# Last FFN of an eight-layer transformer kernel: from every expert on every token to 15 sorted slots a step

## The chip, the cores and the metric

The kernel runs on the 8 cores of one Trainium2 chip. Each core takes 4 of the 32 sequences (4 x 256 = 1,024 tokens of 128 features) and holds all weights itself; the cores exchange nothing. The metric is the device time in microseconds (us) of the slowest core.

## The reference

Four transformer layers, each an attention and a feed-forward network (FFN) with a residual and a layer norm behind each. Only the last FFN is touched. It is a mixture of experts (E = 8, F = 256, two experts a token):

```python
gout = x @ Wgate + bgate
topv, topi = jax.lax.top_k(gout, K)            # K = 2
topw = jax.nn.softmax(topv, axis=-1)
combine = jnp.sum(jax.nn.one_hot(topi, E, dtype=x.dtype) * topw[..., None], axis=-2)
x1 = jnp.einsum('bsh,ehf->bsef', x, W1) + b1   # 128 -> 256, every expert
x2 = jnp.einsum('bsh,ehf->bsef', x, W2) + b2
z = x1 * x2
g = jnp.einsum('bsef,efg->bseg', z, Wg) + bg   # 256 -> 256
o = g * jax.nn.sigmoid(g) * (jnp.einsum('bsef,efg->bseg', z, Wl) + bl)
y = jnp.einsum('bsef,efh->bseh', o, W3) + b3   # 256 -> 128
return jnp.einsum('bse,bseh->bsh', combine, y)
```

Then `x = layernorm(x + that)` is the output. Everything is float32.

## The kernel before

The layers are named a0, f0, a1, f1, a2, f2, a3, f3 (a: attention, f: FFN); f3 is the one above. There is no scheduler: each engine's instruction stream is written out by hand in a block of its own (`sp`, `pool`, `act`, `pe`, `dve`), engines wait on semaphores, and each engine works strictly in the order written. A step is TOK = 512 tokens (4 tiles of P = 128), so f3 has STEPS = 2 steps. `banks` is PSUM, 8 banks of 512 columns. `xres` holds the rows of all 1,024 tokens, 128 tokens on the partitions; `xT` is one step of them turned (features on the partitions).

Products are made exact enough with the fast format `fp32r` by splitting each operand into an upper part (a cast to fp32r) and a lower part (the rest). A product is then three matmuls: upper x upper, upper x lower, lower x upper (`split_product`, L1346). Weights stand still (they are loaded) and the 512 turned tokens stream past them. Upper parts of the f3 weights are cast on ScalarE (ACT) during a3 (L753), lower parts are subtracted on GpSimd (POOL, `lower_part`, L628), one of them on VectorE (DVE, L2395).

In f3 the kernel does this for every expert e of a step:

- PE `first(i, e)`: x1 and x2, 12 matmuls of 128x512 in L1346 (a line that other layers use too). ACT adds b1 (L1113), DVE adds b2 and multiplies (L2372), ACT casts the upper part of z (L1117), DVE subtracts the lower (L2376).
- PE `gate` (L1788) and `linear` (L1799): g and the linear branch, 12 matmuls of 128x512 each. ACT takes the sigmoid (L1124), DVE makes o (L2384, L2388).
- PE `down(e)` (L1808): 16 plain f32 matmuls of 128x128; DVE adds `comb[:, t, e] * y` to `r` (L2202).

Routing: PE makes the logits (L1769), DVE the two best of each token in `route` (L2161 to L2190: many operations on 128x32 numbers), ACT a tanh (L1143), from which the shares `comb` follow. Behind the last expert of a step comes `layer_norm` (L1907, L1911, POOL L601 and L603, L1916) and the store of the step's rows (SP, L570).

In a3, POOL multiplies the probabilities by the inverse sums (L698, L701), four groups u a step; in the last step it subtracts lower part 2 between groups 0 and 1, and parts 3 and 5 at the start of f3. SP sends the row maxima of a0 back into `q_p` by DMA once per slot (`max_rows`, L492), with the loads of later layers between them in the same queue (the branches `if g == ...`).

## Time and profile before

| what | value |
|---|---|
| time, median of 3 runs (lowest to highest) | 772.84 us (772.38 to 774.58) |
| the profiled execution's own time | 771.38 us |
| its span on the core shown (core 4, the slowest) | 769.6 us |
| spans of the 8 cores | 765.9 to 769.6 us |
| busy: PE / DVE / ACT / POOL | 87% / 64% / 50% / 30% of the span |
| PE busy and granted clock, 581 us to the end | 173.7 of 189 us, 0.96 of full |

PE is TensorE's matmuls, PEld its weight loads, which lie beside them. A row of the profile gives engine, line of the kernel, operation, output and inputs by their names, shapes, how often (x), busy time and the mean of one in ns; a bracket or an arrow names what the engine had waited for. The granted clock is the share of the full TensorE clock of 2.4 GHz.

### The profile page before, as it was taken

What the parts mean: (1) busy time and instruction counts of PE and PEld (TensorE: products, weight loads), DVE (VectorE), ACT (ScalarE), POOL (GpSimd) and SP (SyncE); (2) the same over time, 40 slices, a digit from 0 to 9 for tenths busy, and PEclk for the clock granted to TensorE, in tenths of its full rate; (3) what the DMA queues carried; (4) which work ended last, traced back from release to release, by engine and by line L of the source; (5) the groups of instructions that cost most, each with busy time, mean ns of one, the idle gap of its engine ahead of it and who ended that gap; (6) DMA issues with size and microseconds to landing.
All of it is one profiled execution on the core that took longest, in us unless ns stands there. A gap on an engine that the chain in (4) does not pass through costs nothing.

```text
span 769.6 us, 10479 instructions; the slowest of 8 cores (765.9 to 769.6 us)
## 1 busy us (share of the span) xinstructions
PE 666.5 (87%) x3756; PEld 477.3 (62%) x3756; DVE 494.6 (64%) x930; ACT 387.1 (50%) x621; POOL 233.4 (30%) x192
## 2 busy tenths in 40 slices
PE   5799889997999877759999999586766999999995
PEld 3566547875666443526775675363535788878884
DVE  5887744234588423586566667797936866687664
ACT  4577785442687535445564456572512523343330
POOL 3156740101000032544672663053785000000000
PEclk9999999998699789988999999697966999999999
DMA  2221100000000072000000001920000000000000
GB/s 63 70 87 30 20 2 1 1 0 1 3 2 3 2 203 37 1 0 1 1 0 1 1 1 42 283 60 1 1 0 1 0 1 1 1 15 1 0 1 14
DMA packets 23493, 18.34 MB, mean 24 GB/s; under 512 B 3801, under 2 KB 22162, under 8 KB 23442
## 3 DMA queue, kind: packets, MB, share of 16 engines
q1 hardware_dynamic: 23442, 17.68, 8.6%
q8 instruction: 30, 0.49, 0.3%
q14 instruction: 21, 0.17, 0.1%
HBM read 17.02 MB, written 0.52 MB: 23 GB/s over the span
## 4 chain that ended last, share of the span: by engine, by line
PE 66%; DVE 16%; ACT 6%; POOL 5%; issue 5%; DMA 0%; SPq 0%; POOLq 0%; DVEq 0%; ACTq 0%
PE banks L1346 14%; PE banks L1379 6%; PE banks L1788 5%; PE banks L1799 5%; PE banks L1626 5%; PE banks L1203 4%; PE banks L1256 4%; PE banks L1808 4%; PE banks L1215 3%; PE banks L1239 2%; POOL early_r L628 2%; ACT early L782 2%; DVE neg_max L1963 2%; DVE max L2317 1%; POOL mid L701 1%
## 5 line engine op out<-in xcount | busy, mean ns | idle before, releaser
L1346 PE MATMUL banks<-xTr,early_r 128*128 128x512 f32 (+1 forms) x368 | 107.1, 411 | 6.7 <-DVE early L2233 6.7
L1963 DVE TENSOR_REDUCE neg_max<-banks 128x4 f32<-128x1024 f32 x64 | 78.3, 1223 | 29.9 <-PE banks L1215 21.5
L691 POOL TENSOR_TENSOR early<-early 128x512 f32<-128x512 f32 (+1 forms) x48 | 71.4, 1511 | 53.7 <-DVE early L2233 30.9
L1346 PEld LDWEIGHTS banks<-xTr,early_r 128*128 128x128 f32 (+1 forms) x368 | 67.9, 189 | 29.0 <-DVE early L2233 7.2
L601 POOL TENSOR_TENSOR rstd<-mv,epsc 128x4 f32<-128x4 f32 x12 | 2.4, 200 | 257.3 <-DVE mv L1911 257.3
L782 ACT ACTIVATE early<-banks 128x1024 f32<-128x1024 f32 x64 | 64.8, 1013 | 5.2 <-PE banks L1239 4.9
L2240 DVE TENSOR_TENSOR early_r<-early,wg_upper 128x512 fp32r<-128x512 f32 (+2 forms) x52 | 43.8, 849 | 35.6 <-ACT wg_upper L1018 35.6
L1113 ACT ACTIVATE mid<-banks,early 128x512 f32<-128x512 f32 x32 | 22.0, 688 | 74.5 <-PE banks L1346 69.7
L1203 PE MATMUL banks<-xT,aug 128*128 128x256 f32 x192 | 56.9, 427 | 3.0 <-ACT xT L746 2.1
L1215 PE MATMUL banks<-k_p,q_p 64*128 64x256 f32 (+1 forms) x256 | 34.8, 351 | 12.9 <-DVE neg_max L1963 10.3
L1203 PEld LDWEIGHTS banks<-xT,aug 128*128 128x128 f32 x192 | 36.6, 210 | 10.4 <-ACT xT L746 2.4
L1346 PE MATMUL banks<-xTr,w_upper 128*128 128x512 f32 x128 | 42.4, 413 | 0.7 <-DVE mid L2388 0.7
L1215 PEld LDWEIGHTS banks<-k_p,q_p 64*128 64x128 f32 (+1 forms) x256 | 21.1, 201 | 34.8 <-issue 16.2
L1379 PE MATMUL banks<-early_r,w_upper 128*128 128x512 f32 x128 | 41.7, 400 | 0.1
L2233 DVE TENSOR_TENSOR early<-banks,early 128x512 f32<-128x512 f32 (+2 forms) x52 | 35.5, 683 | 5.1 <-PE banks L1346 5.0
L1009 ACT ACTIVATE early<-banks 128x512 f32<-128x512 f32 (+2 forms) x52 | 31.0, 597 | 13.0 <-PE banks L1346 10.7
L609 POOL TENSOR_TENSOR rstd<-mv,epsc 128x2 f32<-128x2 f32 x8 | 1.7, 214 | 114.8 <-DVE mv L1992 114.8
L1256 PE MATMUL banks<-early 128*32 128x256 f32 x512 | 36.5, 405 | 0.0
L1705 PE MATMUL banks<-mid,ident 128*128 128x256 f32 x128 | 30.9, 396 | 6.3 <-ACT mid L1089 6.3
L1239 PE MATMUL banks<-q_p,k_p 64*128 64x256 f32 (+1 forms) x256 | 31.2, 322 | 4.6 <-ACT early L782 4.0
L2388 DVE SCALAR_TENSOR_TENSOR mid<-banks,early,mid 128x512 f32<-128x512 f32 x32 | 24.0, 751 | 14.8 <-PE banks L1799 12.6
L1124 ACT ACTIVATE mid<-banks,early 128x512 f32<-128x512 f32 x32 | 21.9, 687 | 23.1 <-PE banks L1788 23.1
(274 smaller groups left out, 1573.3 us busy)
## 6 DMA issues: line engine op xcount, KB each, us to landing
early<-in_L_ffn_h_wT SPq DMA_DIRECT2D x8, 256.0 KB, 3.2
early<-in_L_ffn_W SPq DMA_DIRECT2D x2, 1024.0 KB
early<-in_L_ffn_Wg SPq DMA_DIRECT2D x2, 1024.0 KB
early<-in_L_ffn_Wl SPq DMA_DIRECT2D x2, 1024.0 KB
mid<-in_L_ffn_Wg SPq DMA_DIRECT2D x1, 1408.0 KB, 8.6
mid<-in_L_ffn_Wu SPq DMA_DIRECT2D x1, 1408.0 KB, 13.6
mid<-in_L_ffn_Wd SPq DMA_DIRECT2D x2, 512.0 KB, 14.7
early<-in_L_ffn_W SPq DMA_DIRECT2D x2, 512.0 KB
```

The lines of the kernel that those rows point to most:

```text
L691: pool.tensor_tensor(h, h, share2[0:n, j % 2, :], op=ALU.mult).then_inc(s["scaled"], 1)
L782: act.activation(pT[g % 2][:, 4 * pair:4 * pair + 4, :], banks[:, 0:2, :].rearrange("p b (k q) -> p (b k) q", k=2), ACT.Exp, scale=float(H ...
L1203: ins = pe.matmul(bk[:, j_ * S:(j_ + 1) * S], aug[:, j_, col, :], xT[:, o:o + S], start=True, stop=True)
L1215: ins = pe.matmul(bank[2 + m][:, q * S:(q + 1) * S], q_p[rows_, col, o + q * P:o + (q + 1) * P], k_p[rows_, col, o:o + S], start=True, sto ...
L1239: ins = pe.matmul(bank[m][:, half * S:(half + 1) * S], k_p[rows_, col, o + half * P:o + (half + 1) * P], q_p[rows_, col, o:o + S], start=T ...
L1256: ins = pe.matmul(bank[4][32 * hh:32 * hh + 32, 0:S], vh[:, b % 2 * 2 + k, HU * j + hh, :], pT[g % 2][:, 2 * hh + k, :], start=(k == 0), s ...
L1346: ins = pe.matmul(to, w[a], x[:, b, :], start=(k == 0), stop=(k == 2))
L1379: ins = pe.matmul(bank[c][:, :], w[a][:, k, c * P:(c + 1) * P], h[part][:, k, :], start=((part, k, a) == (0, 0, 0)), stop=((part, k) == OR ...
L1626: ins = pe.matmul(bank[4][:, :], w[a], h2r[x][b][0:n, c, :], start=(j == 0 and c == 0 and m == 0), stop=(j == E2 and c == 2 and m == 2))
L1788: ins = pe.matmul(bank[2 + c][:, :], WGr[a][f][:, e, c * P:(c + 1) * P], z3r[e % 2][:, b, f, :], start=(f == 0 and n == 0), stop=(f == 1 a ...
L1963: dve.tensor_reduce(neg_max[:, g % 2, :, 2 * pair:2 * pair + 2].rearrange("p q b -> p b q"), banks[:, 2:4, :].rearrange("p b (q n) -> p b ...
L2240: dve.tensor_tensor(h2r[1][b][0:n, c, :], h2[b][0:n, c, :], h2r[0][b][0:n, c, :].bitcast(F32), ALU.subtract)\
```

## The change

Each of the 512 x 2 pairs (token, expert) of a step is given a place in a list sorted by expert, with each expert's part padded up to whole slots of 128 rows: at most 15 slots a step, `SLOTS` = 30 in all. The rows are written to DRAM at their places by indirect DMAs of POOL (`sort`), read back slot by slot (SP, `take_slots`), and each slot is computed with its own expert's weights alone; PE reads the expert's number from SBUF into a register (`choose`) and addresses the weights with it. Now the slot's rows stand still and the weights stream. Results go to DRAM (`keep_y`) and come back by indirect gathers (`gather`); `combine` adds them with their shares. The layout of a slot makes PE turn x, z and o (5 transposes); biases come in as a matmul of a one-hot `sel` with the bias rows. The gate function is a Silu. To place a pair, PE counts pairs per expert (`ranks`) and DVE works out the places (`bases`, `places`) and each slot's expert (`experts`). The lists in DRAM are zeroed once, by two DMAs during a0. In a3, POOL's lower parts 2 and 3 move behind its products.

```diff
+NS = 2 * TOK // P + E3 - 1
+SLOTS = STEPS * NS
+PER = 5
...
+            if g == 11:
+                sp.wait_ge(zeros_ready, 1)
+                for i in range(STEPS):
+                    sp.dma_start(sorted3[i].rearrange("(s p) c -> p s c", p=P),
+                                 max3[:, 0:P].rearrange("p (a c) -> p a c", a=1).broadcast_to([P, NS, P])).then_inc(slots_zeroed, 16)
...
+        def take_slots(i, first, last):
+            if i == 0:
+                sp.wait_ge(*of("b_lower", 2))
+            sp.wait_ge(s["sorted"], 16 * 2 * TPI * (i + 1))
+            for g in range(first, last):
+                if i:
+                    sp.wait_ge(*of("xt_full3", (i - 1) * NS + PER * (g + 1)))
+                sp.dma_start(slots3[:, PER * g:PER * (g + 1), :],
+                             sorted3[i].rearrange("(s p) c -> p s c", p=P)[:, PER * g:PER * (g + 1), :]).then_inc(s[f"landed{g}"], 16)
+        def keep_y(n):
+            i, k = divmod(n, NS)
+            sp.wait_ge(*of("y_evac", n + 1))
+            sp.dma_start(result3[i][k * P:(k + 1) * P, :], y3[:, n % 4, :]).then_inc(s[f"y_stored{n % 4}"], 16)
+        take_slots(0, 0, NS // PER)
+        for n in range(SLOTS):
+            keep_y(n)
+            if n == 9:
+                take_slots(1, 0, 2)
+            if n == 12:
+                take_slots(1, 2, NS // PER)
...
+            def sort(i, t):
...
+                pool.wait_ge(*of("index", i + 1))
+                for k in range(2):
+                    pool.indirect_dma_start(sorted3[i][:, :], bass.IndirectOffsetOnAxis(index[:, i, k, t:t + 1], 0),
+                                            xres[:, i * TPI + t, :], None).then_inc(s["sorted"], 16)
...
+            def gather(i, t):
+                if t == 0:
+                    for q in range(4):
+                        pool.wait_ge(s[f"y_stored{q}"], 16 * kept((i + 1) * NS, q))
...
+                for k in range(2):
+                    pool.indirect_dma_start(yg3[:, k, t, :], None, result3[i][:, :],
+                                            bass.IndirectOffsetOnAxis(index[:, i, k, t:t + 1], 0)).then_inc(s[f"gathered{i}"], 16)
...
+            def select(n):
+                i, k = divmod(n, NS)
+                pool.wait_ge(*of("expert", i + 1))
...
+                if n >= 4:
+                    pool.wait_ge(*of("y_full", n - 3))
+                pool.tensor_scalar(sel3[0:64, n % 4, :], whose_all[i][0:64, k:k + 1].broadcast_to([64, P]), row_id[0:64, :], None,
+                                   ALU.is_equal).then_inc(s["sel"], 1)
...
+            for t in range(TPI):
+                sort(0, t)
+            for n in range(SLOTS):
+                if NS > n >= 8 and n - 8 < TPI:
+                    sort(1, n - 8)
+                if NS + 4 <= n < NS + 4 + TPI:
+                    gather(0, n - NS - 4)
+                if n == NS + 10:
+                    inverse_std(s, 0)
+                select(n)
+            for t in range(TPI):
+                gather(1, t)
...
-                        if i == STEPS - 1 and u == 0:
-                            lower_part(l, 2)
+                    if i == STEPS - 1:
+                        pool.wait_ge(*W(s, "last_p", i, 1, 1))
+                        lower_part(l, 2)
...
+            if l == "a3":
+                lower_part(l, 3)
...
+            for m in range(SLOTS + 2):
+                if m == 0:
+                    take_xT(s, 1)
+                if m < SLOTS:
+                    first_half(m)
+                if m + 2 < SLOTS:
+                    slot_upper(m + 2)
+                if m >= 2:
+                    turned_out(m - 2)
+                if 1 <= m <= SLOTS:
+                    silu(m - 1)
+                if m < SLOTS:
+                    z_upper(m)
+                if m == 3:
+                    tanh(1)
+                if m >= 2:
+                    result(m - 2)
...
+            def ranks(i):
...
+                for t in range(TPI):
+                    to = bank[5][:, 32 + 8 * t:40 + 8 * t]
+                    for b in range(t):
+                        pe.matmul(to, ones, both[:, 8 * b:8 * b + 8], start=(b == 0), stop=False)
+                    pe.matmul(to, before_me, both[:, 8 * t:8 * t + 8], start=(t == 0), stop=True)
+                for t in range(TPI):
+                    ins = pe.matmul(bank[5][:, 64:72], ones, both[:, 8 * t:8 * t + 8], start=(t == 0), stop=(t == TPI - 1))
+                ins.then_inc(s["rank_full"], 1)
...
+            def choose(n):
...
+                chosen[n] = pe.value_load(expert[0:1, n:n + 1], min_val=0, max_val=E3 - 1)
...
+            def first(n):
...
+                pe.wait_ge(*of("sel", n + 1))
...
+                pe.matmul(bank[n % 2][:, :], sel3[0:64, n % 4, :], bias_rows[0][:, 0:2 * I3], start=True, stop=False)
+                for a, b in ((0, 0), (0, 1), (1, 0)):
+                    ins = pe.matmul(bank[n % 2][:, :], xr3[:, n % 2, a, :], W12r[b][:, :, bass.ds(e, 1), :].rearrange("p w a f -> p w (a f)"),
+                                    start=False, stop=(a == 1))
...
+            def gate(n):
...
+                pe.wait_ge(*of("z_lower", n + 1))
...
+                pe.matmul(bank[2 + n % 2][:, :], sel3[0:64, n % 4, :], bias_rows[0][:, 2 * I3:4 * I3], start=True, stop=False)
+                for f in range(2):
+                    for a, b in ((0, 0), (0, 1), (1, 0)):
+                        for g, w in enumerate((WGr, WLr)):
+                            ins = pe.matmul(bank[2 + n % 2][:, g * I3:(g + 1) * I3], zr3[:, n % 2, a, f * P:(f + 1) * P],
+                                            w[b][f][:, bass.ds(e, 1), :].rearrange("p a g -> p (a g)"), start=False,
+                                            stop=(f == 1 and a == 1 and g == 1))
...
+            def down(n):
...
+                to = bank[4][:, P:2 * P]
...
+                pe.matmul(to, sel3[0:64, n % 4, :], bias_rows[1], start=True, stop=False)
+                for f in range(2):
+                    ins = pe.matmul(to, oT3[:, n % 2, f * P:(f + 1) * P],
+                                    W3[:, bass.ds(e + f * E3, 1), :].rearrange("p a h -> p (a h)"), start=False, stop=(f == 1))
...
+            for m in range(SLOTS + 2):
+                if m < SLOTS:
+                    first(m)
+                if m + 2 < SLOTS:
+                    turn_slot(m + 2)
+                if m == 0:
+                    pe.wait_ge(*of("index", 1))
+                    turn_x(s, 1)
+                if m == 1:
+                    logits(1)
+                if m >= 2:
+                    turn_o(m - 2)
+                if 1 <= m <= SLOTS:
+                    gate(m - 1)
+                if m == 5:
+                    ranks(1)
+                if m + 1 < SLOTS:
+                    choose(m + 1)
+                if m < SLOTS:
+                    turn_z(m)
+                if m >= 2:
+                    down(m - 2)
...
+            def combine(i):
+                dve.wait_ge(s[f"gathered{i}"], 16 * 2 * TPI)
+                for k in range(2):
+                    for t in range(TPI):
+                        dve.scalar_tensor_tensor(out=r[:, t, :], in0=yg3[:, k, t, :], scalar=parts3[:, i, k, t:t + 1],
+                                                 in1=r[:, t, :] if k else xres[:, i * TPI + t, :], op0=ALU.mult, op1=ALU.add)\
+                            .then_inc(s["summed"], 1)
+                    dve.wait_ge(*of("summed", (2 * i + k + 1) * TPI))
...
+            rest(4)
+            route(s, 0, bank[5], bgate3, 0)
+            route(s, 0, bank[5], bgate3, 1)
+            marks(0)
+            bases(0)
+            places(0)
+            experts(0)
+            rest(5)
+            for n in range(2):
+                slot_lower(n)
+            for m in range(SLOTS + 2):
+                if m < SLOTS:
+                    product(m)
+                if m + 2 < SLOTS:
+                    slot_lower(m + 2)
+                if m in (2, 3):
+                    route(s, 1, bank[5], bgate3, m - 2)
+                if 1 <= m <= SLOTS:
+                    gated(m - 1)
+                if m == 4:
+                    marks(1)
+                if m < SLOTS:
+                    z_lower(m)
+                if m == 6:
+                    bases(1)
+                    places(1)
+                if m == 7:
+                    experts(1)
+                if m == NS + 8:
+                    combine(0)
+                    layer_norm(s, 0)
+            combine(1)
+            layer_norm(s, 1)
```

The blocks stand in the order SP, POOL, ACT, PE, DVE. Per slot, ACT moves from PSUM to SBUF: `slot_upper` 128 columns, `first_half`, `z_upper`, `silu` and `turned_out` 256 each, `result` 128. DVE's `slot_lower` (128 columns), `product`, `gated` and `z_lower` (256 each) are one instruction each with one operand in PSUM. `turn_slot`, `turn_z` and `turn_o` are 1, 2 and 2 transposes. The tiles of a slot are double-buffered (`n % 2`); `sel3` and `y3` are four deep. `rest(4)` and `rest(5)` are lower parts of 128x2048 on DVE. In a3's last step POOL also clears `stage3` (64 x 1,152), where the expert biases are loaded.

## Rows read from the trace of the kernel before

**Rows 1.** The page's head: span, and busy time of each engine.
```profile
span 769.6 us, 10479 instructions; the slowest of 8 cores (765.9 to 769.6 us)
PE 666.5 (87%) x3756; PEld 477.3 (62%) x3756; DVE 494.6 (64%) x930; ACT 387.1 (50%) x621; POOL 233.4 (30%) x192
```
**Rows 2.** Windows: busy us of each engine, then granted PE clock, DMA share, GB/s.
```profile
580.00:600.00 20.00, 14.51 (x46) 11.49 (x46) 16.10 (x26) 6.25 (x9) 10.74 (x4) 0.68 0.01 1
...
640.00:660.00 20.00, 20.00 (x107) 16.92 (x106) 13.41 (x25) 7.32 (x13) 0.00 (x0) 1.00 0.00 0
```
**Rows 3.** The chain that ended last, 645 to 659 us: start, us, what.
```profile
645.25 2.79 PE banks L1346 x12
648.04 2.80 PE banks L1788 x12
650.84 2.80 PE banks L1799 x12
653.64 1.78 PE banks L1808 x16
...
658.22 0.44 PE banks L1173 x4
```
**Rows 4.** Timeline, end of a3 and start of f3: start, us, engine, line.
```profile
553.20 2.37 POOL L698 TENSOR_TENSOR mid<-mid 128x1024 f32<-128x1024 f32 x1
...
557.82 4.55 POOL L628 TENSOR_TENSOR early_r<-early,wg_upper 128x2048 fp32r<-128x2048 f32 x1
...
574.65 3.64 PE L1720 MATMUL banks<-mid,early 128*32 128x256 f32 x32 [1.31 <-POOL mid L701]
...
580.96 1.88 PE L1769 MATMUL banks<-early,xT 128*128 128x8 f32 x8 [0.84 <-DVE stats L1907]
...
582.69 1.20 PE L1346 MATMUL banks<-xTr,w_upper 128*128 128x512 f32 x2
...
583.30 1.12 DVE L1916 TENSOR_SCALAR xres<-r,mv,rstd 128x128 f32<-128x128 f32 x4 [1.40 <-POOL rstd L603]
...
588.01 6.57 DVE L2376 TENSOR_TENSOR mid_r<-mid,mid_r 128x512 fp32r<-128x512 f32 x2
...
589.08 4.94 POOL L628 TENSOR_TENSOR early_r<-early,k 128x2048 fp32r<-128x2048 f32 x1
594.50 2.28 DVE L2395 TENSOR_TENSOR early_r<-early,q 128x2048 fp32r<-128x2048 f32 x1
```
**Rows 5.** Timeline, the end of the kernel.
```profile
761.91 1.12 DVE L2202 SCALAR_TENSOR_TENSOR r<-banks,comb,r 128x128 f32<-128x128 f32 x4 [2.21 <-PE banks L1808]
763.07 0.87 DVE L1907 BATCH_NORM_STATS2 stats<-r 128x6 f32<-128x128 f32 x4
```
**Rows 6.** Groups by form, whole span: line, engine, shapes, count, busy us, mean ns.
```profile
L797 ACT COPY early<-banks 128x256 f32<-128x256 f32 x32 | 11.8, 368 | 13.7 <-PE banks L1256 13.7
L2335 DVE TENSOR_TENSOR r<-banks,xres 128x256 f32<-128x256 f32 x4 | 1.7, 422 | 8.6 <-PE banks L1730 8.6
L2041 DVE TENSOR_TENSOR early<-early 128x128 f32<-128x128 f32 x4 | 0.9, 277 | 0.0
L591 POOL MEMSET aug<- 128x1024 f32 x2 | 1.9, 952 | 1.4 <-DVE xres L1998 1.4
L603 POOL TENSOR_TENSOR rstd<-rstd,mhalf 128x4 f32<-128x4 f32 x12 | 12.1, 1007 | 0.9
L698 POOL TENSOR_TENSOR mid<-mid 128x1024 f32<-128x1024 f32 x6 | 14.2, 2368 | 21.6 <-DVE mid L2326 21.6
```
**Rows 7.** Groups of DVE by form from 581 us on.
```profile
L2376 DVE TENSOR_TENSOR early_r<-mid,early_r 128x512 fp32r<-128x512 f32 x16 | 10.9, 688 | 0.6
...
L2163 DVE TENSOR_TENSOR rt<-rt,pref 128x32 f32<-128x32 f32 x4 | 0.8, 192 | 0.1
```
**Rows 8.** Timeline of SP, its DMA issues, in a0 and in a3.
```profile
84.50 0.43 SPq L459 DMA_DIRECT2D aw<-in_L_attn_Wv  x1
88.19 1.02 SPq L492 DMA_DIRECT2D q_p<-max_row  x2
...
492.33 5.83 SPq L459 DMA_DIRECT2D early<-in_L_ffn_W  x2
```
**Rows 9.** Timeline of a0: the matmuls that need the row sent at 88.19.
```profile
93.84 0.40 PE L1239 MATMUL banks<-q_p,k_p 64*128 64x256 f32 x4
```
**Rows 10.** DMA issues: KB each, median us from issue to landing.
```profile
out_x<-xres SPq DMA_DIRECT2D x2, 256.0 KB, 2.3
xres<-in_x SPq DMA_DIRECT2D x2, 256.0 KB, 3.5
```
**Rows 11.** Timeline of f3, logits of step 1 and transposes at full clock.
```profile
673.16 0.96 PE L1769 MATMUL banks<-early,xT 128*128 128x8 f32 x8
```

More of the change, by code:

```diff
@@ L9 @@
 F32R = mybir.dt.float32r
+U32, I32 = mybir.dt.uint32, mybir.dt.int32
 ALU = mybir.AluOpType
@@ L339, in build @@
                "p_done", "last_p", "c_full", "c_evac", "t_full", "resid", "zeroed"],
-        "f3": ["x1_full", "x1_evac", "v_full", "v_evac", "g_full", "sig", "g_used", "y_full", "y_evac", "logits_full", "logits", "route", "gap",
-               "tanh", "ct_full", "ct_evac", "w_upper", "w_lower", "w_rest", "x_upper", "x_lower",
-               "z_upper", "z_lower"],
+        "f3": ["logits_full", "logits", "route", "gap", "tanh", "w_upper", "w_lower", "b_loaded", "sorted", "gathered0", "gathered1"]
+              + [f"landed{g}" for g in range(NS // PER)] + [f"y_stored{q}" for q in range(4)],
     }
@@ L681, in step @@
             def step(i, more):
+                if l == "a3" and i == STEPS - 1:
+                    pool.wait_ge(s["split"], 2 + STEPS * PROJ3)
+                    pool.memset(stage3, 0.0).then_inc(sems["f3"]["b_zeroed"], 1)
                 if l == "f2":
@@ L1147, in ffn3, with tanh, slot_upper @@
-            for i in range(STEPS):
-                step(i, i + 1 < STEPS)
+            def tanh(i):
+                act.wait_ge(*W(s, "gap", i, 1, 1))
+                act.activation(rs[:, 5, :], rs[:, 4, :], ACT.Tanh, scale=0.5).then_inc(s["tanh"], 1)
+            def slot_upper(n):
+                act.wait_ge(*of("xt_full3", n + 1))
+                if n >= 2:
+                    act.wait_ge(*of("h_full", n - 1))
+                act.copy(xr3[:, n % 2, 0, :], bank[4][:, 0:P]).then_inc(s["x_upper"], 1)
@@ new lines, in result @@
+            def result(n):
+                act.wait_ge(*of("y_full", n + 1))
+                if n >= 4:
+                    act.wait_ge(s[f"y_stored{n % 4}"], 16 * (n // 4))
+                act.copy(y3[:, n % 4, :], bank[4][:, P:2 * P]).then_inc(s["y_evac"], 1)
+            act.wait_ge(s["b_loaded"], 32)
+            act.copy(bias_rows[0], stage3[:, 0:4 * I3]).then_inc(s["b_upper"], 1)
+            act.copy(bias_rows[1], stage3[:, 4 * I3:BIASES]).then_inc(s["b_upper"], 1)
+            tanh(0)
@@ L1848, in ffn3, with logits @@
-            for i in range(STEPS):
-                step(i, i + 1 < STEPS)
+            chosen = {}
+            def logits(i):
+                pe.wait_ge(*W(s, "xT_ready", i, 1, 2))
+                for t in range(TPI):
+                    ins = pe.matmul(bank[5][:, t * 8:(t + 1) * 8], xT[:, t * P:(t + 1) * P], wgate3, start=True, stop=True)
+                ins.then_inc(s["logits_full"], 1)
+            def ranks(i):
+                pe.wait_ge(*of("hot", i + 1))
+                both, ones = rt[:, 6, :, :].rearrange("p t e -> p (t e)"), ones_r[:, :].bitcast(F32)
+                for t in range(TPI):
[6 more added lines that the diff above has]
+                ins.then_inc(s["rank_full"], 1)
@@ new lines, in ffn3 @@
+            logits(0)
+            ranks(0)
+            choose(0)
+            for n in range(2):
+                turn_slot(n)
+            for m in range(SLOTS + 2):
[20 more added lines that the diff above has]
+                    down(m - 2)
@@ L2422, in ffn3, with rest, link @@
-            for i in range(STEPS):
-                step(i, i + 1 < STEPS)
+            def rest(n):
+                w, upper_, lower = SPLIT["a3"][n]
+                dve.wait_ge(s["w_upper"], n + 1)
+                dve.tensor_tensor(lower, w, upper_.bitcast(F32), ALU.subtract).then_inc(s["w_rest"], 1)
+            steps_done = [0]
+            def link(ins):
+                steps_done[0] += 1
+                ins.then_inc(s["place"], 1)
+                dve.wait_ge(*of("place", steps_done[0]))
@@ new lines, in ffn3 @@
+            dve.wait_ge(*of("b_upper", 2))
+            for upper_, a in zip(bias_rows, (0, 4 * I3)):
+                lower = upper_[32:64, :]
+                dve.tensor_tensor(lower, stage3[32:64, a:a + lower.shape[1]], lower.bitcast(F32), ALU.subtract)\
+                    .then_inc(s["b_lower"], 1)
+            rest(4)
[5 more added lines that the diff above has]
+            experts(0)
@@ new lines, in ffn3 @@
+            rest(5)
+            for n in range(2):
+                slot_lower(n)
[20 more added lines that the diff above has]
+                    layer_norm(s, 0)
```

412 lines of the change are left out of this document (199 added, 213 removed).

## The prediction

> **What bounds the kernel now.** I read the page's head first: PE is busy 87% of the span and no other engine is above 64% [rows 1]. The windows then show that the last FFN is the densest part: from about 600 us PE is busy for all of a 20 us window at the full 2.4 GHz, the other engines are not, and POOL stands idle [rows 2]. The chain of work that ended last has nothing but PE in it there: per expert 2.79 + 2.80 + 2.80 us for 36 matmuls of 512 columns and 1.78 us for 16 of 128 [rows 3]. That is 10.17 us per expert and step, 16 times: 162.7 us of the 189 us from the first logits (580.96) to the end. So only what PE does per row counts, plus what stands before the first and behind the last product. Those two ends are short now: at the start the logits are followed by a first product within 2 us, with one stop of 4.6 us at 590 to 594.6, where DVE is held [rows 4]; behind the last product come 1.1 us of adding and 6.5 us from the norm's first statistics (763.07) to the end of the span [rows 5].
>
> **What the slots cost on PE.** A matmul of 512 columns comes every 0.2325 us (2.79 / 12), a 128x128 one with its weight load every 0.111 (1.78 / 16), a transpose every 0.11 (0.44 / 4) [rows 3]. The gate's products have 256 fast columns, a form with no row at this size: half of 0.2325 is the lower bound (0.116), 0.2325 itself the upper; I take 0.12, as a load and a matmul are seen to follow each other in 0.111. Per slot: `first` 4 x 0.2325 = 0.93; `gate` 0.2325 + 12 x 0.12 = 1.67; 5 transposes 0.55; `down` 3 x 0.111 = 0.33. Together 3.48 us, times 30 = 104.4. PE's array work falls by 58.3 us. It is not 15/32 of the old because of biases, transposes and the split gate.
>
> Two things in a slot have no row: the load of the expert's number into a register of PE, and the register addresses of 17 matmuls (3 + 12 + 2). Below, they cost nothing: 13 matmuls of `gate` are queued ahead of `choose`. Above, each addressed matmul costs one more pair spacing of 0.111 (1.9 us) and each load as much as an issue of SP, 0.43 [rows 8]: 2.3 us a slot. PE is seen to take a load and an 8-column matmul in 0.96 / 8 = 0.12 us [rows 11], so its stream is not much faster than the array; I take 0.1 us a slot, which makes 3.58 and 107.4 us.
>
> **Whether the other engines keep up.** ACT has six copies a slot: four of 256 columns at 0.368 [rows 6] and two of 128, which I put at 0.28: 2.0 us, 2.4 with waits. DVE has three of 256 at 0.422 and one of 128 at 0.28 [rows 6]: 1.6. Both are below 3.58. The tightest chain runs from the end of `gate(m-1)`: Silu, `z_upper`, `z_lower`, about 0.2 + 0.4 + 0.4 + 0.45 = 1.5 us. PE has `turn_z`, `down`, `first(m+1)`, `turn_slot` and `turn_o` to do meanwhile, 0.22 + 0.33 + 0.93 + 0.11 + 0.22 = 1.8 us. It is covered with 0.3 us to spare, so PE sets the pace. Where that cover fails, the next `gate` is late by the rest.
>
> **The way to the first slot.** First the gain in a3: POOL's lower part of 4.55 us no longer stands between its products, whose end releases PE at 574.65 [rows 4]; clearing `stage3` comes in (1.1 us from the 0.952 of a 128x1024 memset [rows 6]): 3.4 us earlier. The norm then ends at 581.0 instead of 584.4, and POOL starts lower part 3 at 579.9, to 584.5. DVE is held by it: two DVE operations that read two SBUF operands and take 0.69 us each elsewhere [rows 7] took 6.57 us, until POOL ended its pass at 594.0 [rows 4]. So the biases' lower parts (1.3 us) and `rest(4)`, 2.28 us [rows 4], begin at 584.5 and end at 588.1. The Trainium skill says the same (SBUF — State Buffer, Who interferes with whom: an exclusive lock, whoever starts first blocks the other for its whole instruction); by a trace without that hold the sum would be 3.5 us lower. Routing: 13 operations of 0.192 and a gap each, 0.22 [rows 7], then tanh and three more: 3.9 us, 592.0. `ranks`: 14 small matmuls at the low clock, 1.88 / 8 = 0.235 each [rows 4]: 595.5. `bases` and `places`: 10 operations, 2.3 us: 597.8. Eight indirect DMAs on POOL: no row. An issue on SP takes 0.43 [rows 8], a POOL pass over 128x1024 2.37, POOL's own smallest power operation 1.0 [rows 6]; I take 1.0 each, with 0.4 and 2.4 as ends. 605.8, and 2.3 us to landing [rows 10]: 608.1. `take_slots` 0.4 + 3.0 (2.3 to 3.5 [rows 10]): 611.5. Turning and splitting slot 0: 1.0. The first product starts at 612.5, where it was 582.7: the sort costs almost 30 us, in which PE does nothing.
>
> **The loop.** 107.4, and 5.5 of filling, draining and the logits of step 1, 2.0 for the low clock after the wait (as before: 0.68 in [rows 2]), and four lumps in step 1's preparation and step 0's end. `ranks(1)` 14 x 0.1 = 1.4 on PE; marks and routing on DVE 1.0; `bases` and `places` behind `z_lower(6)`, 2.3 us ahead of `product(7)`, 1.0 beyond the cover; `combine(0)` and the norm behind `z_lower(23)`, 2.2 + 3.8 = 6.0 us ahead of `product(24)`, 4.6 beyond it. Sum 8.0. Together 122.9: the last result is out at 735.4.
>
> **The end.** Store 0.4 + 2.3 [rows 8, 10], eight gathers 8.0 and 2.3 to landing, `combine` 8 x 0.277 = 2.2 [rows 6], then the 6.5 us of [rows 5]: 21.8, so 757.2. Nothing lies beside them.
>
> **The zeroing.** The two DMAs that clear the lists stand in SP's queue ahead of the maxima of slot 12. They are 3,840 pieces of 512 bytes; the 2,048 such pieces of W3 took 5.83 us [rows 8]: 10.9 us from about 85 on, so to 96. The maxima sent at 88.19 are needed at 93.84 [rows 9] and would land at about 97: 3 us, in a part where PE has no other work in hand. Ends 0 and 10.
>
> **Sum.** 757.2 + 3.0 = 760.2 against the span of 769.6: 9.4 us less. The profiled execution took 771.38, so 762.0; against the median of 772.84, 763.4.
>
> **Rivals.**
> *A, the stream of PE instructions sets the slot, slower.* The mechanism sits in `first` and `gate`: if each register-addressed matmul needs time in PE's sequencer, the 13 matmuls behind each wait come more slowly than the array takes them, and `choose` can't be hidden behind a queue that is empty. It decides from 0.31 us a slot (9.4 / 30) above my 3.58, 18 ns per addressed matmul. Half of the upper bound above, 1.05 us over mine, gives 31 us: 795. For it speaks that no row shows such a matmul; against it that 13 queued matmuls cover a lot. The skill has a floor of about 600 ns for a load into a register (DMA: Bandwidth & Descriptors, Latency and other measured facts: `tensor_load`); uncovered that would be an estimated 18 us, no run here shows it. Chance 0.27.
> *B, all the unknowns are small.* Indirect DMAs at 0.5 (-8), no register cost (-3), zeroing hidden (-3), lumps half as long (-3): 747. Chance 0.22.
> *C, the ends are longer, or engines behind PE hold it.* Indirect DMAs at 1.7 us cost 11 us at the two ends, and eight pairs of them in front of `select` (3.4 of 3.58 us each) begin to hold `sel`: about 775. Chance 0.11.
> My forecast: 0.40, own range 756 to 770.
>
> **How the numbers follow.** 0.3% (2.3 us) is about what a measurement of this kernel can tell from no change. Faster: 0.37 of mine, all of B, 0.01 of C: 0.60. Same: 0.02 and 0.04 of C: 0.06. Slower: A, 0.01 and 0.06: 0.34. The range goes from B's time to past the middle of A: 746 to 797; 0.08 lies below and about 0.12 above.
>
> **What would show it.** PE idle for some 20 to 30 us between the logits and the first slot; then slots of 3.5 to 3.7 us with PE above 90% busy at the full clock (A: 4 us and more, with gaps in front of matmuls that no engine explains); POOL instructions of about 1 us at the sort; 22 us from the last `down` to the end; a gap in a0 near 94 us; POOL's last product in a3 ending near 571 instead of 574.6. I would be wrong above all by the slot's length, which counts thirty times, and by the indirect DMAs, which count sixteen times.

## The result and the profile after

| | median, us | ratio to before | 95% interval |
|---|---|---|---|
| before, same chip | 773.61 (772.38 to 774.58) | | |
| after | 817.44 (816.64 to 818.1) | 1.0567 | 1.0546 to 1.0588 |

The change costs 44 us. The prediction was 763.4 us, faster; the time lies above its range (746 to 797) too. Some executions of every kernel run several per cent longer, at a lower granted clock on one die or both; medians and ratios here leave them out. Three views place the loss. First the page's head, where span, cores and the share of each engine stand:

```profile
span 815.6 us, 11299 instructions; the slowest of 8 cores (807.3 to 815.6 us)
PE 663.6 (81%) x3766; PEld 462.5 (57%) x3766; DVE 439.7 (54%) x895; ACT 378.9 (46%) x703; POOL 279.8 (34%) x255
```

PE's work was to fall by 58 us; its busy time is about what it was [rows 1]. The windows of the last FFN (length, busy time of PE, PEld, DVE, ACT and POOL with their instruction counts, granted clock as a share of 2.4 GHz, DMA share, GB/s):

```profile
620.00:640.00 20.00, 15.56 (x51) 10.89 (x52) 3.62 (x11) 5.33 (x14) 0.18 (x1) 0.55 0.18 50
660.00:680.00 20.00, 19.57 (x88) 14.49 (x88) 7.04 (x26) 5.71 (x20) 7.82 (x9) 0.78 0.08 27
700.00:720.00 20.00, 20.00 (x113) 14.79 (x112) 5.88 (x18) 7.67 (x27) 2.37 (x4) 1.00 0.11 31
```

At 700 to 720 PE is "busy" without a break at the full 2.4 GHz, as in the stretches of before [rows 2], and all others wait for it. Yet it passes only 113 matmuls. A slot has 27 (records of a plain 32-bit product counted double), so a slot takes 20 x 27 / 113 = 4.8 us, where 3.58 was predicted. A busy PE is not yet an array at work. The timeline of PE over one slot of that stretch (start, duration, engine, line, tiles, shape; equal neighbours are joined) shows where:

```profile
704.59 0.27 PE L1944 MATMUL banks<-ident,aug 128*128 128x128 f32 x1
704.70 0.38 PE L1991 MATMUL banks<-ident,mid 128*128 128x128 f32 x2
705.01 0.50 PE L1977 MATMUL banks<-xTr,mid_r 64*128 64x512 f32 x1
705.44 0.39 PE L1981 MATMUL banks<-wg_upper,mid_r 128*128 x1
705.66 0.28 PE L1981 MATMUL banks<-q,mid_r 128*128 x1
...
706.97 0.38 PE L1966 MATMUL banks<-ident,mid 128*128 128x128 f32 x2
707.28 0.32 PE L2001 MATMUL banks<-k,mid_r 64*128 64x128 f32 x1
707.53 0.71 PE L2003 MATMUL banks<-early,mid 128*128 x4
708.17 0.50 PE L1955 MATMUL banks<-xTr,mid_r 64*128 64x512 f32 x1
708.60 0.50 PE L1957 MATMUL banks<-w_upper,mid_r 128*128 x1
708.94 0.39 PE L1957 MATMUL banks<-early_r,mid_r 128*128 x1
709.17 0.39 PE L1957 MATMUL banks<-w_upper,mid_r 128*128 x1
709.40 0.27 PE L1944 MATMUL banks<-ident,aug 128*128 128x128 f32 x1
```

Read the starts, not the durations. From 704.59 to 709.40 is one slot, 4.81 us. Between two 128-row products of 512 columns lie 0.23 us (708.94 to 709.17), the 0.2325 of before [rows 3], and the twelve gate products of 256 columns follow each other in 0.12, as I took them. But each bias product (L1977, L2001, L1955: 64 rows, all others have 128) has air around it: 0.31 us from the pair of transposes before it, 0.43 to the product behind it, 0.22 or 0.34 to the next. In the view of the weight loads the same places are idle for a reason that no engine and no DMA explains:

```profile
705.01 0.18 PEld L1977 LDWEIGHTS banks<-xTr,mid_r 64*128 64x128 f32 x1 [0.17 <-issue]
705.44 0.19 PEld L1981 LDWEIGHTS banks<-wg_upper,mid_r 128*128 128x128 f32 x1 [0.25 <-issue]
707.28 0.18 PEld L2001 LDWEIGHTS banks<-k,mid_r 64*128 64x128 f32 x1 [0.17 <-issue]
708.60 0.19 PEld L1957 LDWEIGHTS banks<-w_upper,mid_r 128*128 128x128 f32 x1 [0.25 <-issue]
```

All four stand at a place where the number of rows changes (two other changes, at 707.53 and 708.17, carry no bracket). But L1981 and L1957 are also the first products whose address comes from a register, so rival A of the prediction fits these rows as well. That is what the first experiments had to tell apart.

The start of f3, POOL and DVE, one view each (the sort is L716, DVE's share of the last probabilities L2500, the a3 norm's subtraction L2097, rest(5) L2539):

```profile
583.70 4.49 POOL L706 TENSOR_TENSOR early_r<-early,wg_upper 128x2048 fp32r<-128x2048 f32 x1
605.84 3.09 POOL L716 DMA_INDIRECT sorted<-xres,aw  x1 [17.65 <-DVE aw L2574]
609.23 0.97 POOL L716 DMA_INDIRECT sorted<-xres,aw  x1 [0.30 <-issue]
```

```profile
569.63 5.85 DVE L2500 TENSOR_TENSOR mid<-mid 128x1280 f32<-128x1280 f32 x1
583.77 5.28 DVE L2097 TENSOR_SCALAR xres<-r,mv,rstd 128x128 f32<-128x128 f32 x4 [1.40 <-POOL rstd L681]
...
605.55 2.28 DVE L2539 TENSOR_TENSOR early_r<-early,k 128x2048 fp32r<-128x2048 f32 x1
```

PE stands idle from the logits at 581.43 to 622.26, except for the ranks. Its first slot product comes at 623.88; the first product of before came at 582.69 [rows 4].

### The profile page after: what moved, and what is told of

The parts are those of the page before. It is cut to its first block, busy times and chain, and to the rows that moved or that the text cites. A ratio compares the mean times of both kernels' runs of the same rounds, so it can differ in the third digit from the quotient of the medians.

```text
span 815.6 us, 11299 instructions; the slowest of 8 cores (807.3 to 815.6 us)
## 1 busy us (share of the span) xinstructions
PE 663.6 (81%) x3766; PEld 462.5 (57%) x3766; DVE 439.7 (54%) x895; ACT 378.9 (46%) x703; POOL 279.8 (34%) x255
## 4 chain that ended last, share of the span: by engine, by line
PE 66%; DVE 14%; POOL 6%; issue 6%; ACT 5%; DMA 2%; SPq 1%; POOLq 0%; DVEq 0%; ACTq 0%
PE banks L1493 10%; PE banks L1981 6%; PE banks L1526 5%; PE banks L1403 4%; PE banks L1773 4%; PE banks L1350 4%; PE banks L1957 4%; PE banks L1362 3%; PE banks L1386 3%; PE banks L2003 2%; PE banks L1955 2%; PE banks L1977 2%; ACT early L910 1%; DVE max L2487 1%; DVE neg_max L2144 1%
## 5 line engine op out<-in xcount | busy, mean ns | idle before, releaser
L1493 PE MATMUL banks<-xTr,early_r 128*128 128x512 f32 (+1 forms) x304 | 81.4, 412 | 6.7 <-DVE early L2401 6.7
L1493 PEld LDWEIGHTS banks<-xTr,early_r 128*128 128x128 f32 (+1 forms) x304 | 55.5, 188 | 26.0 <-DVE early L2401 7.2
L736 POOL TENSOR_SCALAR mid_r<-aw 64x128 fp32r<-64x128 f32 x30 | 18.0, 601 | 103.0 <-PE banks L2003 102.8
L2604 DVE TENSOR_TENSOR mid<-banks,mid 128x256 f32<-128x256 f32 x30 | 12.7, 424 | 56.4 <-ACT mid L1259 54.6
L2593 DVE TENSOR_TENSOR mid<-banks,mid 128x256 f32<-128x256 f32 x30 | 12.7, 424 | 51.3 <-ACT mid L1247 43.3
L1981 PE MATMUL banks<-wg_upper,mid_r 128*128 x120 | 37.4, 322 | 0.0
L1259 ACT ACTIVATE mid<-banks 128x256 f32<-128x256 f32 x30 | 11.5, 384 | 52.2 <-PE banks L1981 50.7
```

What stands on the lines that cost most here:

```text
L1493: ins = pe.matmul(to, w[a], x[:, b, :], start=(k == 0), stop=(k == 2))
L1981: ins = pe.matmul(bank[2 + n % 2][:, g * I3:(g + 1) * I3], zr3[:, n % 2, a, f * P:(f + 1) * P], w[b][f][:, bass.ds(e, 1), :].rearrange("p ...
```

## The experiments

All times are medians beside runs of the kernel before on the same chip (773.3 to 774.8 us there). The ratio is an estimate of its own with a 95% interval, not the quotient of two medians. "Loop" is the mean over the eight cores of the profiled execution from the first to the last of the 30 first-product biases, "start" that of the first. In the recorded expectations, theory R says that the registers cause the gaps, theory S that the changes of rows do.

| kernel | us | ratio to before, interval | start | loop |
|---|---|---|---|---|
| after | 817.4 | 1.0567 (1.0546 to 1.0588) | 621.4 | 157.7 |
| fixed | 818.5 | 1.0594 (1.0556 to 1.0632) | 622.1 | 155.8 |
| rows128 | 786.6 | 1.0172 (1.0117 to 1.0227) | 622.3 | 124.9 |
| down1 | 812.1 | 1.0496 (1.0475 to 1.0517) | 620.7 | 150.1 |
| rows_down | 781.9 | 1.0112 (1.0085 to 1.0138) | 621.6 | 119.2 |
| one64 | 792.9 | 1.0231 (1.0204 to 1.0258) | 621.3 | 132.2 |
| h_order | 778.4 | 1.0042 (1.0012 to 1.0072) | 617.9 | 119.7 |
| h_zero | 780.5 | 1.0101 (1.0062 to 1.0141) | 621.2 | 119.4 |
| h_early | 775.4 | 1.0020 (0.9996 to 1.0044) | 616.7 | 120.0 |
| h_all | 768.8 | 0.9955 (0.9917 to 0.9993) | 610.1 | 119.3 |
| best1 | 769.4 | 0.9931 (0.9910 to 0.9953) | 608.5 | 124.4 |
| best2 | 764.8 | 0.9861 (0.9836 to 0.9886) | 598.6 | 126.9 |
| best2_fixed | 762.5 | 0.9854 (0.9798 to 0.9910) | 600.5 | 127.0 |

**fixed: no registers on TensorE.**

```diff
-chosen[n] = pe.value_load(expert[0:1, n:n + 1], min_val=0, max_val=E3 - 1)
+chosen[n] = n % E3
-W12r[b][:, :, bass.ds(e, 1), :]
+W12r[b][:, :, slice(e, e + 1), :]      # the gate's and down's weights likewise
```

> The changed kernel with slot n given expert n mod 8 as a constant: no register load and no register address on TensorE (the output is then that of other experts). In the trace of the changed kernel a slot takes 4.81 us of TensorE at full clock against 3.58 predicted. Theory R (the register loads and the address instructions cause the idle 0.17 and 0.25 us ahead of weight loads): a slot falls by about 0.7 us to 4.1, and the kernel by 30 times that, some 21 us, to about 796. Theory S (the step from 64-row bias products to 128-row products and back causes them): a slot stays at 4.7 to 4.8 and the kernel within 3 us of 817.

Measured: 818.5 us, no gain. The timeline of PE has the same gaps, now in front of products with a constant address:

```profile
700.65 0.50 PE L1977 MATMUL banks<-xTr,mid_r 64*128 64x512 f32 x1
701.08 0.39 PE L1981 MATMUL banks<-wg_upper,mid_r 128*128 128x256 f32 x1
701.31 0.28 PE L1981 MATMUL banks<-q,mid_r 128*128 128x256 f32 x1
```

0.43 and 0.23 again, where the gate of after has 0.43 and 0.22. A slot is 4.81 us as in after (700.24 to 705.05). Theory R falls, and with it rival A's mechanism: a register load and 17 register addresses a slot cost nothing that can be seen. In the trace of after the loads themselves have a length:

```profile
L1933 PEldq TENSOR_LOAD <-aw x30: 297/303/492, 605.7 to 779.2; - x30
```

That is 0.30 us in the median (the middle of the three ns figures), beside the products. The prediction cited about 0.6 us from the Trainium skill (DMA: Bandwidth & Descriptors, Latency and other measured facts); this trace does not agree, and the measurement decides.

**rows128: bias products over all rows.**

```diff
-stage3 = aug_flat[0:64, 0:BIASES]
-bias_rows = [xTr[0:64, :, :]..., k3[1][0:64, 0, 0:P]]
+stage3 = aug_flat[:, 0:BIASES]
+bias_rows = [xTr[:, :, :]..., k3[1][:, 0, 0:P]]
-pe.matmul(to, sel3[0:64, n % 4, :], bias_rows[1], start=True, stop=False)
+pe.matmul(to, sel3[:, n % 4, :], bias_rows[1], start=True, stop=False)      # and the two others
-pool.tensor_scalar(sel3[0:64, ...], whose_all[i][0:64, k:k + 1]..., row_id[0:64, :], ...)
+pool.tensor_scalar(sel3[:, ...], whose_all[i][:, k:k + 1]..., row_id[:, :], ...)
```

> The changed kernel with the three bias products of a slot over all 128 rows instead of 64, the rows above 64 filled with zeros: the same result, the same number of products and columns, registers as before. Theory S: the gaps at each bias product go (0.20 behind the gate's and the first product's bias, 0.09 ahead of two of them, some 0.1 behind the third): 0.6 to 0.8 us a slot, 18 to 24 us in all, to about 796. Theory R: no change, 817.

Measured: 786.6, 31 us less than after. More rows of zeros, same columns, and PE is faster. One slot of it (701.08 to 704.76, 3.68 us):

```profile
701.08 0.39 PE L1966 MATMUL banks<-ident,mid 128*128 128x128 f32 x2
701.22 0.30 PE L2001 MATMUL banks<-k,mid_r 128*128 128x128 f32 x1
701.36 0.66 PE L2003 MATMUL banks<-early,mid 128*128 x4
701.77 0.48 PE L1955 MATMUL banks<-xTr,mid_r 128*128 128x512 f32 x1
702.09 0.39 PE L1957 MATMUL banks<-w_upper,mid_r 128*128 x1
702.32 0.39 PE L1957 MATMUL banks<-early_r,mid_r 128*128 x1
...
703.03 0.48 PE L1977 MATMUL banks<-xTr,mid_r 128*128 128x512 f32 x1
703.34 0.28 PE L1981 MATMUL banks<-wg_upper,mid_r 128*128 x1
703.46 0.29 PE L1981 MATMUL banks<-q,mid_r 128*128 x1
...
704.76 0.39 PE L1966 MATMUL banks<-ident,mid 128*128 128x128 f32 x2
```

Set start by start against the slot of after, the difference stands at the three biases and nowhere else. Gate: 0.17 ahead of it (0.31 to 0.14), 0.12 behind it, 0.10 one product on. Down: 0.17 ahead, 0.11 behind, 0.23 in the pair. First product: 0.11 and 0.11. Together 1.12 us, 30 x 1.12 = 34. It came out larger than the 0.6 to 0.8 us expected: the differences ahead of two biases, where the rows step down to 64, are 0.17 us each and not 0.09, and the pair behind the third lost 0.23.

**down1: the down product in one pass.**

```diff
-act.copy(oT3[:, n % 2, :], bank[7][:, 0:I3])
+act.copy(oT3r[:, n % 2, :], bank[7][:, 0:I3])      # the same memory, written in the rounded format
...
+act.copy(W3r, W3)                                  # once, in place, ahead of the slots
```

> The changed kernel with the down product in the rounded format, in one pass: its weights are rounded in place once and its turned input is rounded as it is copied out. In the trace of the changed kernel the two plain 32-bit products of a slot leave four records of 0.16 us, 0.64 us for the two. If the plain format is what costs, the pair takes 0.12 to 0.24 us and a slot 0.40 to 0.52 less: 12 to 16 us in all, 801 to 805. If the pair is long for its register addresses, no change.

Measured: 812.1 us, 5 less. Its inputs are now rounded, so this product is less exact. From the pair to the bias behind it is 0.37 us instead of 0.64, a slot 4.54 (700.19 to 704.73):

```profile
704.36 0.44 PE L2009 MATMUL banks<-early_r,mid_r 128*128 x2
704.73 0.50 PE L1959 MATMUL banks<-xTr,mid_r 64*128 64x512 f32 x1
```

The plain format costs 0.27 us a slot, where 0.40 to 0.52 were expected. With all biases over 128 rows the pair takes 0.41 us plain (rows128) and 0.22 in one pass (rows_down), so a part of the 0.64 was the change of rows.

**rows_down: both.** The edit is the sum of the two.

> Both edits together (128-row bias products, one-pass down product). If S and the format are both right and TensorE still sets the pace: a slot of 3.6 to 3.8 us and 817 - 21 - 14 = 782 us. If another chain (ScalarE and VectorE between the products of a slot) becomes the bound: above 4 us a slot, 790 and more. Under R with the format right: 803.

Measured: 781.9, as expected, but by luck: the two parts are 31 and 5 us where 21 and 14 were put. In its timeline a slot takes 3.46 us (699.88 to 703.34), less than the 3.6 to 3.8 expected.

**one64: one bias over 64 rows again.**

```diff
-pe.matmul(bank[n % 2][:, :], sel3[:, n % 4, :], bias_rows[0][:, 0:2 * I3], ...)
+pe.matmul(bank[n % 2][:, :], sel3[0:64, n % 4, :], bias_rows[0][0:64, 0:2 * I3], ...)
```

> The kernel with 128-row bias products and the one-pass down product (781.9 us), with one of a slot's three bias products, that of the first product, over 64 rows again. Theory S (each step from 64 rows to 128 costs a stall of the array): the product behind it starts 0.43 us after the bias instead of 0.29 to 0.32 and the next 0.34 instead of 0.23, so a slot rises from 3.46 to 3.7 us and the kernel by 7 to 10 us, to 789 to 792. If the stalls need all three, or have to do with the other edits: within 3 us of 782.

Measured: 792.9, 11.0 us more than rows_down (9 by the ratios, as the two did not run side by side), a little above the 7 to 10 expected. The slot is 3.81 us (700.51 to 704.32), 0.35 more, and 30 x 0.35 = 10.5. The loop is 13.0 longer in the one execution profiled. The stall is back at this product alone (0.42 and 0.34 us to the next starts), while the gate's bias in the same slot has none:

```profile
700.75 0.48 PE L1981 MATMUL banks<-xTr,mid_r 128*128 128x512 f32 x1
701.07 0.28 PE L1985 MATMUL banks<-wg_upper,mid_r 128*128 x1
...
703.09 0.49 PE L1959 MATMUL banks<-xTr,mid_r 64*128 64x512 f32 x1
703.51 0.50 PE L1961 MATMUL banks<-w_upper,mid_r 128*128 x1
703.85 0.40 PE L1961 MATMUL banks<-early_r,mid_r 128*128 x1
```

With this the cause of the gaps is shown: 64-row products put in among 128-row ones cost, taken out they cost nothing. What the array does in a gap no run shows.

**h_order, h_zero, h_early, h_all: the way to the first slot**, each on rows_down.

```diff
 # h_order
-            if l == "a3":
-                lower_part(l, 3)          # POOL, in a3
...
+                if n == 1:
+                    lower_part("a3", 3)   # POOL, behind select(1)
...
+            dve.wait_ge(s["sorted"], 16 * 2 * TPI)
             rest(5)
```

> On top of the kernel with 128-row bias products and the one-pass down product (781.9 us): GpSimd's lower part 3 waits until the first sort's indirect DMAs are issued, and VectorE's rest(5) until they have landed. Theory L (two engines hold each other in passes over SBUF): the last norm's subtraction, 5.28 us beside that lower part in the changed kernel, takes the 1.1 us that it has elsewhere, and the first indirect DMA, 3.09 us beside rest(5), about 1.0: the first slot product starts 5 to 6 us earlier, 776 us. If other waits end last there (the ranks, the routing): no change, 782.

Measured: 778.4; the ratio falls by 0.7 points, 5.4 us, the slots start 3.7 us earlier. In its trace the norm's subtraction takes 1.12 us instead of 5.28 and the first indirect DMA 1.22 instead of 3.09. The hold is shown to cost, but a part of it only moved: rest(5) took 6.88 us here, and 6.90 in h_all, which has the same edit, beside the lower part that now stands behind the sort, ahead of the first slot's own subtraction.

```diff
 # h_zero: the two zeroing DMAs of SP
-            if g == 11:                   # in a0's loop
-                sp.wait_ge(zeros_ready, 1)
-                for i in range(STEPS):
-                    sp.dma_start(sorted3[i]...)
...
         for g in range(NG):
             max_rows("a1", g)
+        sp.wait_ge(zeros_ready, 1)
+        for i in range(STEPS):
+            sp.dma_start(sorted3[i]...)
```

> On the same base: SyncE sends the zeros to the sorted rows behind the last row-maxima transfer of layer a1 instead of in layer a0. If those transfers delay the row maxima of a0 (the predicted 3.0 us, and some 4 us that a3 starts later in the changed kernel): 778 to 779 us. If the delay has another cause: 782.

Measured: 780.5, by the ratios 1 us less than rows_down and inside its interval: no change that can be told. The mean over the cores of the first norm statistics, which end a0, is 155.5 us before, 160.0 in after, 158.8 in rows_down and 157.3 here. So the transfers hold a0, by 1.5 to 2.7 us, but kernels whose a0 is the same differ as much among themselves (157.9 in down1, 161.1 in h_early). At f2's first product of POOL before, after, rows_down and h_zero stand at 352.7, 355.9, 355.5 and 355.8: what little a0 gained is not seen there any more. Why stays open.

```diff
 # h_early, PE, last step of a3; ACT and DVE likewise
+                    if not more and u == 1:
+                        turn_x(*after("a3", i))
+                    if not more and u == 2:
+                        pe.wait_ge(w_loaded["f3"], NW["f3"])
+                        logits3(0)
                     sums(i, u)
```

> On the same base: the routing of the first 512 tokens (transposes, logits, both picks, tanh, marks) goes into the last step of layer a3, whose x for them is ready 30 us before its end, and only the ranks and all behind them stay at the start of the last FFN. Theory G (the chain from the last norm to the first slot product, 42 us in which TensorE works 10, took the gain): the indirect DMAs start 12 to 16 us earlier and the kernel takes 766 to 771. If the moved pieces lengthen a3 by as much as they take from the head: 778 to 782.

Measured: 775.4, by the ratios 7 us less than rows_down and not 12 to 16. The slots start 4.9 us earlier. The timelines of DVE and POOL show one reason: the small operations of the routing now lie beside POOL's products.

```profile
561.65 2.28 DVE L2354 TENSOR_TENSOR rt<-rt,pref 128x32 f32<-128x32 f32 x1
563.96 0.19 DVE L2355 TENSOR_REDUCE rs<-rt 128x4 f32<-128x32 f32 x1
564.18 2.04 DVE L2356 TENSOR_TENSOR rt<-rt,rs 128x32 f32<-128x32 f32 x1
...
578.19 4.45 DVE L2490 TENSOR_SCALAR aw<-rs 128x4 f32<-128x4 f32 x1
```

```profile
561.53 2.35 POOL L826 TENSOR_TENSOR mid<-mid 128x1024 f32<-128x1024 f32 x1
563.85 2.33 POOL L829 TENSOR_TENSOR mid<-mid 128x1024 f32<-128x1024 f32 x1
...
578.09 4.52 POOL L708 TENSOR_TENSOR early_r<-early,wg_upper 128x2048 fp32r<-128x2048 f32 x1
```

A multiplication of 32 columns that takes 0.19 us alone ends with POOL's pass: 2.28 and 2.04 us; four columns took 4.45. The reductions between them are not held. The Trainium skill says that DVE and POOL share one pair of ports under an exclusive lock (SBUF — State Buffer, Who interferes with whom); the trace agrees.

> All three on the same base. The gains lie one behind the other in the chain, so by L, G and the zeros' transfers together 782 - 5 - 13 - 3 = 761 us, 14 below the kernel before. If they overlap (an earlier routing leaves its wait to the last lower part or to the sort): 766 to 772.

Measured: 768.8 us, ratio 0.9955 (0.9917 to 0.9993): by the ratios 12 us less than rows_down, where 21 were expected; the slots start 11.5 us earlier. It is the first version below the kernel before.

**best1, best2: what the rows pointed to.** best1 is h_early with the bias lowers in the last norm's wait, and rest(5), rest(4) and the last lower part on DVE behind the sort:

```diff
+            dve.wait_ge(s["sorted"], 16 * 2 * TPI)
             rest(5)
...
+                if m == 0:
+                    rest(4)
+                    rest(3)               # was POOL's lower part 3
```

> On top of the kernel with the routing in a3 (775.4 us): what held the first sort is taken out of its way. The bias lowers go into the last norm's wait, rest(4), rest(5) and the last lower part go to VectorE behind the sort (2.3 us there against 4.5 on GpSimd). Theory L (passes over SBUF that hold each other and the chain): the first indirect DMA issues 3 to 4 us earlier and the slots start as soon as their rows land: 768 to 771 us. If the moved passes delay the first gate product as much: 775.

Measured: 769.4, by the ratios 7 us less than h_early. The slots start 8.2 us earlier, the loop is 4.4 us longer.

```diff
 # best2, POOL: sort(0, .) ahead of the last norm, lower part 2 to DVE; ranks, bases and places go ahead of it on PE and DVE
                     if i == STEPS - 1:
-                        pool.wait_ge(*W(s, "last_p", i, 1, 1))
-                        lower_part(l, 2)
+                        sort_first()
```

> On top of best1: the ranks, bases, places and the eight indirect DMAs of the first sort go ahead of the last norm of a3, since they need only the x of the first 512 tokens; the last norm and three more passes lie behind them. Theory G: the indirect DMAs start at about 582 us instead of 592 and the first slot product at 600 to 603 instead of 612 to 621: 757 to 762 us, 13 to 18 below the kernel before. If GpSimd's indirect DMAs and VectorE's passes hold each other in a3's tail: 766 to 772.

Measured: 764.8 us, ratio 0.9861 (0.9836 to 0.9886), 10 us faster than the kernel before. The first indirect DMA goes out at 585.1 instead of 605.8:

```profile
585.11 1.22 POOL L715 DMA_INDIRECT sorted<-xres,aw  x1 [4.50 <-DVE aw L2508]
```

The slots start at 598.6, a little ahead of what was expected. The loop is 7.7 us longer than in rows_down, 5.6 of it before the fourth slot: the moved passes are partly paid for there, and the total misses the expected 757 to 762.

> The fastest version so far (764.8 us) with slot n given expert n mod 8 as a constant: no register load, no register address (the output is that of other experts). With the stalls behind the bias products gone TensorE runs its products back to back at 3.46 us a slot, so a cost of the registers that was hidden before would show now. Theory S: 3.46 us a slot and 762 to 767 us. If registers cost 0.1 us a slot, as the prediction put it: 3.36 and 761 to 762.

Measured: 762.5 us, ratio 0.9854 against 0.9861, and the same loop (127.0 and 126.9). Here too the output is that of other experts. The interval (0.9798 to 0.9910) is too wide to tell 3 us, the register term of the prediction, from nothing; the slots do tell: 3.47 us with registers (704.17 to 707.64) and 3.46 without (701.47 to 704.93). Even where PE runs its products back to back, registers cost nothing.

## Why the prediction was wrong, by its own steps

Against the span that the steps add up to (760.2) the profiled 815.6 is 55.4 us more: 8.4 before the first slot (623.9 against 612.5 + 3.0), 46.1 in the loop (169.0 against 122.9), 0.9 behind it.

- **What bounds the kernel.** That PE sets the pace, in the slots too, holds.
- **What the slots cost on PE: the step that failed.** The step put a slot at 3.58 us; it takes 4.81. 30 x (4.81 - 3.58) = 37 us. Missing was a term that the step did not have: three times a slot the products go from 128 rows to 64 and back, 1.12 us (34 us in all). A second term was too small: `down` was priced at 3 x 0.111, from 1.78 us for 16 matmuls [rows 3]. But the loops of `down` in the kernel before make 8 products per expert (4 tiles x 2 halves); a plain 32-bit product leaves two records. A product is 0.222, the pair 0.44 and not 0.22, 6.6 us in all, and the array sum from the prediction's own rows is 3.70. That is what rows128 runs at (3.68); that rows_down's 3.46 meets the predicted 3.48 says nothing for this kernel, as rows_down has `down` in one pass. The register term of 0.1 us was 0 (fixed, best2_fixed). I priced the bias products as if only their columns counted. The trace of before had the price, in a0, where scores over 64 rows, products over 128 and blocks of 32 columns alternate. I took no row from there for it. The weight loads of that stretch, one view of the kernel before:

```profile
61.52 0.59 PEld L1256 LDWEIGHTS banks<-early 128*32 128x32 f32 x16 [0.33 <-issue]
62.52 0.20 PEld L1298 LDWEIGHTS banks<-ident,early 128*128 128x128 f32 x2 [0.41 <-issue]
62.88 0.30 PEld L1215 LDWEIGHTS banks<-k_p,q_p 64*128 64x128 f32 x4 [0.17 <-issue]
```

  Each of these idle times in front of a weight load is one change of shape, 0.17 to 0.41 us; inside a group there is little, as the four 64-row loads of L1215 take 0.30 us together. Two more changes of that stretch, at 60.45 and 63.55, leave 0.13 us and carry no bracket. Six changes a slot at 0.13 to 0.17 us would have been an estimated 0.8 to 1.0 us: the predicted time would have been 787 to 794. The Trainium skill has the rule (TensorEngine Tiling (Array Packing), Key Properties): changing the tiling mode drains the engine. The experiments agree that a change between 64 and 128 rows costs: 1.12 us for three excursions, 0.35 for one. Whether it is a drain they do not show.
- **The other engines keep up.** Right. In the slots ACT waits for PE, and DVE for ACT, for up to 1.9 us at a time.
- **a3's tail.** The 3.4 us were not had. POOL's last products came earlier, but DVE's own share of them was held by POOL for 5.85 us (1.49 in h_early; its row in after is 569.63), so the last context began at 575.58 instead of 574.65. Then the norm's subtraction was held as well, 5.28 us beside the lower part that I let start at 579.9. I had used this hold for the next operations and not for these two: `rest(4)` ended at 592.8, where the steps with the zeroing say 591.1.
- **Routing, places.** 3.9 and 2.3 us predicted; 592.73 to 596.45 and 602.69 to 604.93. Right.
- **Ranks.** 3.5 predicted, 6.2 measured: the same misreading as in `down`. The 1.88 us of [rows 4] are 4 logit products with 8 records, 0.47 us a product; 14 of them would have given 6.6.
- **Indirect DMAs.** 1.0 each predicted; 0.96 and 0.30 between two, and 3.09 for the first, which rest(5) holds. 11.9 us instead of 8.0. Without a DVE pass beside it the first takes 1.22 (h_order, best1, best2).
- **The loop's extras.** 15.5 predicted (fill, low clock, lumps), 24.7 measured (169.0 less 30 x 4.81). Three stretches at 1.2 GHz are larger than the 2.0 us I gave: until 638 after the idle start; 758 to 768 behind `combine(0)` and the norm, where PE sat idle for 2.97 us and then ran a slot in 8.0 us instead of 4.8; and 662 to 668, where the granted clock is 0.50 although PE was busy throughout. Ahead of that one stand the small products of `ranks(1)`, 655.8 to 659.1, 3.3 us where 1.4 was put, and the slot behind them took 8.1 us (661.12 to 669.21). That the ranks brought the clock down is not shown.
- **The end.** 21.8 predicted, 22.7 measured (last result at 792.9). Right.
- **The zeroing.** 3.0 predicted; a0 ends 4.5 us later, 1.5 to 2.7 of it gone in h_zero, and a3 starts 2.9 later. The transfers explain a part of that in a0; with them moved, the layers behind a1 are as late, for a reason that stays open, and the time does not fall. So the amount fits and the mechanism is shown in part.
- **Rivals.** B and C name terms that were not the cause. A named the slot, the gaps in front of matmuls, and 795 us; that gaps came was luck, as its mechanism is refuted. The case had no rival with a stall between shapes, and the range ended where A's half price did.

Open is what holds the layers between a1 and f2 when the zeros are sent there, what lowers the clock behind `ranks(1)`, and how much of the 34 us is the step down to 64 rows and how much the step back; the start-by-start differences put 0.34 us of 1.12 ahead of two biases, where nothing but the step down happens.

## What to carry to other kernels

When you price products of a new kind by their columns, look at their rows too: a product over 64 rows between products over 128 costs more than its columns, and filling it with zeros to 128 is cheaper. Look in the trace for idle weight loads put down to "issue" and see whether the shape changes there. Count the products in the code before you divide a row's time by its count: a plain 32-bit product leaves two records. The sort in front of this mixture of experts began to pay only when the way to it was laid beside other work: in the first version PE was idle for 34 of 40 us there, and the rows of the first 512 tokens had been ready some 30 us before the logits.

## What the runs showed of the hardware

- A change between 64-row and 128-row products on TensorE: 0.35 us for one 64-row product of 512 columns among 128-row ones, 1.12 us for three, beside their own time.
- A register load on TensorE and 17 register-addressed products a slot: no cost (818.5 us without, 817.4 with; slots of 3.46 and 3.47 us at the faster version). A load has 0.30 us of its own, hidden.
- A plain 32-bit product leaves two records and takes about twice as long: two of 128 columns 0.41 us, 0.22 in the rounded format, at 2.4 GHz.
- An indirect DMA of 128 rows of 512 bytes: 0.94 to 0.97 us on GpSimd and 0.27 to 0.31 to the next, both for scatter and gather.
- VectorE operations of 4 to 32 columns, 0.17 to 0.19 us alone, took 2.0 to 4.5 us beside a GpSimd pass; reductions of 32 columns between them did not.
